# A tree over all structures instead of tokens: moving a text encoder beside an image encoder in one fused kernel

## The chip, the cores and the metric

The kernel runs on one core of one Trainium2 chip. What counts is the device time of one execution in microseconds, the median of several runs. Everything said about single instructions comes from one profiled execution.

## The reference, cut to what matters

A batch of 64 items has a 128x128 picture and 32 text ids each. Both become tokens of 64 numbers, 96 tokens per item, which pass one attention block and one block of experts.

```python
# image: two levels of a 2-D Haar transform, 7 maps, each resized to 8x8, 64 tokens
maps = wavedec2_maps(imgs, 2)
proc = [jax.image.resize(m, (B, 8, 8), method='bilinear') for m in maps]
h_img = stack(proc).reshape(B, 7, 64).transpose(0, 2, 1) @ W + b          # [64, 64, 64]
# text: 2048 structures, each a binary tree of 8 leaves and 7 operators
h = layer_norm(comp_emb[leaf_ids])                                        # [2048, 8, 64]
while h.shape[1] > 1:                                                     # 8 -> 4 -> 2 -> 1
    cat = concatenate([op_emb[op_ids[:, off:off + n]], h[:, 0::2], h[:, 1::2]])
    h = layer_norm(cat @ W_bin + b_bin)
root = h[:, 0]
h_txt = where(struct_indices > 1, root[struct_indices], 0)                # [64, 32, 64]
h = concatenate([h_img, h_txt], axis=1)                                   # [64, 96, 64]
h = h + attention(layernorm(h))     # 3 dilations, windows of 3 tokens, mean, projection
h = h + experts(layernorm(h))       # 8 experts, the 2 best by router logits
```

There are 2048 structures, and also 64 x 32 = 2048 text tokens.

## The kernel before, in words

All instructions stand in an order written out by hand, one list for each engine, with semaphores between them. SP is the queue of loads and stores, POOL is GpSimd.

**Layout.** The item b and a half of the tokens make the partition: tokens 0 to 47 of the 64 items lie in partitions 0 to 63, tokens 48 to 95 in 64 to 127. `hall` holds the 48 token columns, `zall` the normed tokens with 3 columns of halo on each side, `uv` their two projections. The 48 columns are worked in 12 chunks of 4 (`CH`, `NCH`). Image tokens fill the first half and 16 columns of the second, text tokens the other 32 of it.

**Image.** `rows_transformed(q)` multiplies each of a quarter's 16 pictures (stationary, 128x128) with `gt` (32 columns); ACT copies the result to `o1` (`save_o1`). 32 matmuls then transform the columns, DVE gathers the maps in `ya`, PE transposes them to `yt`, and six `embed(i)` matmuls of 512 columns make tokens. Then `biases()` folds the experts' norm offset into `b1` and `br`.

**Text.** Each token's 15 ids are gathered by POOL (16 indirect DMAs, L431) with the token as row index, transposed on PE, written to `idrows` in memory and read back spread over all partitions, 256 tokens at a time (L405, L410). DVE compares them with `iota3` to one-hots (`one_hots(g)`, L1105 and L1107). The tree runs in ten steps, `text(g, ...)`, one list per engine: level one (`x0`) of group g, level two (`x1`) of group g-1, level three (`x2`) of group g-2. Level one is 112 bf16 matmuls with tables `tab` and `opab`, split in three parts each. Each level is then squared on ACT (`sq`), summed on DVE (`ss`), made a root on POOL (`rt`, L444 and L446), scaled on DVE, and transposed on PE for the next level. DVE's last product of a group goes right into `hall` (L1137 to L1145). PSUM bank 4 holds level one's result; ACT copies it to `x1s` so that PE can go on.

**Attention and experts.** After the tree, `norm1(n)` for n = 0, 1, 2 (DVE `stats1`, POOL, ACT `z1_`, PE `transpose1` and `project`, ACT `save_uv`) prepares three chunks, the last chunk first, since its edge is the halo of another. Then come 15 turns. Turn k has the scores and values of chunk k, router and norm of chunk k-1, experts of chunk k-2, and `norm1` of chunk step k+3. In a turn POOL works in this order: `summed`, `norm1`, its third of the values, `last_products(k+1)`, the second norm, `bias`. DVE's scores for dilations 0 and 1 go to `prod`; the third reduction (L1188) reads `plast`, which POOL makes in `last_products`.

## Time and profile before

| what | value |
|---|---|
| median of 3 runs | 475.43 us (475.33 to 476.42) |
| the profiled execution | 479.58 us |
| its span, first to last instruction | 477.8 us |
| mean granted TensorE clock | 0.898 |
| busy: PE, DVE, POOL, ACT | 364.6, 278.6, 218.8, 194.8 us |

A row's line number is that of the kernel; L736 is the helper through which most matmuls are issued, so its rows are told apart by the tiles, written as result<-moving,stationary. An fp32 matmul stands as two instructions. PEld is the load of the stationary operand. "issue" is time in which an engine waited for nothing that the profile shows.

### The profile page before, as it was taken

The numbers are of one execution on the slowest core, as the hardware profiler recorded it, in microseconds if no ns is written. First come the engines' busy times: TensorE is split into PE (matmuls) and PEld (weight loads), VectorE is DVE, ScalarE is ACT, GpSimd is POOL, SyncE is SP. The second block draws the span as 40 slices with busy tenths as digits, with TensorE's granted clock in tenths as the row PEclk, the third lists the DMA queues.
The fourth block names the chain that finished last, engine by engine and source line by source line (L and its number), as shares of the span: only waits on it lengthen the run. The fifth ranks groups of instructions, "written<-read, shape, count | busy, mean of one in ns | idle before, by whom it ended". The sixth has DMA issues, their size and how long they took to land.

```text
span 477.8 us, 7173 instructions
## 1 busy us (share of the span) xinstructions
PE 364.6 (76%) x2484; PEld 230.1 (48%) x2484; DVE 278.6 (58%) x860; ACT 194.8 (41%) x406; POOL 218.8 (46%) x254
## 2 busy tenths in 40 slices
PE   2999987897676245688888879797979888786871
PEld 2988547797665112463434345352525353434320
DVE  1104114565654218667697979788887859495421
ACT  0210311323321253327464837466564616163651
POOL 6701001354353526454474757566574628172332
PEclk9999999778975555778999999999999989799997
DMA  7800134322000000000000000000000000000000
GB/s 235 238 1 0 29 143 167 132 117 87 1 3 0 1 0 0 1 0 1 1 0 12 8 5 13 1 11 1 11 1 13 0 11 3 11 0 12 12 5 16
DMA packets 7943, 15.60 MB, mean 33 GB/s; under 512 B 4004, under 2 KB 6052, under 8 KB 7396
## 3 DMA queue, kind: packets, MB, share of 16 engines
q1 hardware_dynamic: 5698, 14.59, 9.1%
q10 hardware_dynamic: 1698, 0.43, 0.5%
q8 instruction: 19, 0.31, 0.3%
q0 software_dynamic: 512, 0.13, 0.2%
q14 instruction: 16, 0.13, 0.1%
HBM read 13.51 MB, written 1.64 MB: 32 GB/s over the span
## 4 chain that ended last, share of the span: by engine, by line
PE 56%; DVE 15%; ACT 11%; POOL 8%; issue 7%; DMA 1%; SPq 1%; POOLq 0%; DVEq 0%; ACTq 0%
PE PS L736 49%; POOL rt L446 5%; PE PS L953 4%; ACT img L673 3%; DVE img L362 3%; ACT img L681 2%; POOL rt L444 2%; ACT reg L643 2%; DVE reg L1105 1%; DVE img L1273 1%; DVE ss L1122 1%; DMA img<-in_img 1%; PE PS L917 1%; DVE img L358 1%; ACT zall L650 1%
## 5 line engine op out<-in xcount | busy, mean ns | idle before, releaser
L673 ACT ACTIVATE img<-PS,b 128x512 f32<-128x512 f32 x96 | 60.4, 680 | 25.9 <-PE PS L736 25.3
L736 PE MATMUL PS<-z2T,w1g 64*128 64x512 f32 x192 | 54.9, 645 | 17.7 <-ACT img L673 17.7
L736 PE MATMUL PS<-img,ident 128*128 128x256 f32 x216 | 57.1, 425 | 5.8 <-DVE img L362 4.5
L736 PE MATMUL PS<-img,w 128*64 128x512 f32 x192 | 53.3, 635 | 7.0 <-DVE img L1273 7.0
L736 PEld LDWEIGHTS PS<-img,ident 128*128 128x128 f32 x216 | 45.3, 214 | 23.0 <-issue 14.6
L477 POOL TENSOR_SCALAR nm<-mm 128x4 f32<-128x4 f32 x24 | 11.1, 463 | 80.0 <-DVE mm L1230 66.1
L1273 DVE TENSOR_TENSOR img<-PS,wf 128x512 f32<-128x512 f32 x48 | 32.8, 683 | 23.1 <-PE PS L953 23.1
L681 ACT ACTIVATE img<-PS,b2c 128x512 f32<-128x512 f32 x48 | 32.9, 685 | 31.8 <-PE PS L736 31.8
L444 POOL TENSOR_SCALAR rt<-ss 128x8 f32<-128x8 f32 (+2 forms) x24 | 8.2, 342 | 78.4 <-DVE ss L1122 77.2
L736 PE MATMUL PS<-tab,reg 128*128 128x64 bf16 x768 | 34.0, 207 | 8.2 <-DVE img L1107 7.5
L736 PE MATMUL PS<-mv,zT 64*128 64x384 f32 x96 | 30.9, 632 | 12.3 <-ACT reg L643 6.7
L953 PE MATMUL PS<-ident,img 128*128 128x128 f32 x192 | 31.3, 286 | 11.7 <-ACT img L681 11.7
L953 PEld LDWEIGHTS PS<-ident,img 128*128 128x128 f32 x192 | 20.3, 140 | 38.3 <-ACT img L681 24.2
L736 PEld LDWEIGHTS PS<-tab,reg 128*128 128x128 bf16 x768 | 32.6, 108 | 8.8 <-issue 7.9
L736 PE MATMUL PS<-gt,img 128*128 128x32 f32 x128 | 27.7, 401 | 9.0 <-DMA img<-in_img 9.0
L358 DVE TENSOR_TENSOR img<-reg,zall 128x768 f32<-128x768 f32 x24 | 27.9, 1161 | 6.9 <-ACT zall L650 6.9
L736 PEld LDWEIGHTS PS<-gt,img 128*128 128x128 f32 x128 | 27.5, 332 | 9.1 <-issue 8.9
L736 PEld LDWEIGHTS PS<-z2T,w1g 64*128 64x128 f32 x192 | 15.0, 187 | 34.8 <-ACT img L673 30.4
L358 POOL TENSOR_TENSOR plast<-reg,zall 128x768 f32<-128x768 f32 x12 | 24.2, 2017 | 16.2 <-ACT zall L650 16.2
L643 ACT COPY reg<-PS 128x384 f32<-128x384 f32 x48 | 20.6, 481 | 23.8 <-PE PS L736 23.8
L362 POOL TENSOR_TENSOR img<-at,reg 128x768 f32<-128x768 f32 x12 | 25.8, 2152 | 5.6 <-DVE at L1213 5.6
L736 PE MATMUL PS<-opab,img 128*128 128x64 bf16 x224 | 28.1, 212 | 0.0
(162 smaller groups left out, 681.8 us busy)
## 6 DMA issues: line engine op xcount, KB each, us to landing
img<-in_img SPq DMA_DIRECT2D x4, 1024.0 KB, 9.0
ids<-idrows SPq DMA_DIRECT2D x4, 960.0 KB, 4.5
zall<-idrows SPq DMA_DIRECT2D x4, 960.0 KB, 5.2
out<-hall SPq DMA_DIRECT2D x24, 64.0 KB, 2.0
w<-in_w SPq DMA_DIRECT2D x3, 256.0 KB
idg<-in_ids,tok POOLq DMA_INDIRECT x16
wqkvT<-in_wqkvT ACTq DMA_DIRECT2D x1, 144.0 KB
wbd<-in_wemb ACTq DMA_DIRECT2D x8, 2.0 KB
```

The costliest lines, as they stand in the source:

```text
L358: return eng.tensor_tensor(out, u, window(D, zall, k * CH, i, 0), ALU.mult)
L362: return eng.tensor_tensor(products(i), a, window(2 * ND * D, uv, k * CH, i, D * (ND + i)), ALU.mult)
L444: t = n_pw.add(pool.tensor_scalar(out, var, scale, add, ALU.mult, ALU.add))
L446: pool.tensor_tensor(out, out, nh[:, 0:n], ALU.pow).then_inc(done, 1)
L477: n_pw.add(pool.tensor_scalar(nm[:, :], mm[:, :, 0], -1.0, None, ALU.mult))
L643: act.copy(uv[:, bass.ds(chunk_of(n) * CH + HALO + t, 1), :], PS[:, (1, 7)[t % 2], 0:2 * ND * D].unsqueeze(1)).then_inc(uv_saved, 1)
L650: i = act.activation(zall[:, bass.ds(c * CH + t + HALO, 1), :].squeeze(1), hall[:, bass.ds(c * CH + t, 1), :].squeeze(1), ACT.Identity, bi ...
L673: act.activation(hT[:, e % NHT, :, :], PS[:, 2 + e % 2, :].rearrange("p (t n) -> p t n", t=CH), ACT.Gelu, bias=b1[:, e:e + 1]).then_inc(h_ ...
L681: act.activation(y2T[:, q % 2, :], PS[:, 4 + q % 2, :], ACT.Identity, bias=b2c[:, q:q + 1]).then_inc(y2T_saved, 1)
L736: return pe.matmul(out, lhsT, rhs, start=start, stop=stop, skip_group_check=True)
L953: i = pe.transpose(PS[:, 4 + q % 2, P * t:P * t + P], y2T[:, q % 2, P * t:P * t + P], ident[:, :])
L1273: dve.tensor_tensor(split(ybuf[:, q, :]), split(PS[:, 4 + q % 2, :]), w, ALU.mult).then_inc(y_saved, 1)
```

## The change

1. **The tree runs over structures.** The 2048 structures replace the 2048 tokens as its columns, so no ids are gathered. The host hands the ids already in rows; they are cast on DVE, written to memory once, and read back in groups of 256. The roots go to memory (`roots`), and the 16 text columns of `hall` are filled by 16 indirect DMAs, four in each of turns 0 to 3 on POOL. Rows 0 and 1 of the roots are set to zero, which replaces the mask.
2. **Token layout.** Image tokens are columns 0 to 31, text tokens 32 to 47, each kind split over both halves of the partitions. Each kind has halos of its own, copied by ACT (`halo_copies`), in steps n = 0, 1, 8 and 9 of the first norm.
3. **Packed loads.** Constants, tables and weights are three arrays made by the host (88 KB, 296 KB and 1.4 MB), in place of some 40 loads.
4. **The image transform ahead of the tree.** `gt` becomes the stationary operand (32 columns), four pictures at a time the moving one (512 columns), into four partition quarters; the result is copied and transposed back. The embeddings, projection products and biases go into steps 1 to 4 of the tree.
5. **The tree's order.** Level one has two PSUM banks and a two-deep ring of one-hots; the copy `x1s` goes; the last level is scaled by ACT and finished by POOL.
6. **Norms beside the tree.** `stats1`, `norm1` and `z1_` of the first three chunks stand in steps 4 to 6, their transposes, projections and copies in steps 5 to 7.

The diff, cut to its core:

```diff
@@ SP: loads, id rows, roots
+            sp.dma_start(idi[:, :], x["ids"]).then_inc(ld_ids, 16)
+            sp.dma_start(tbl[:, :], x["tbl"]).then_inc(ld_tbl, 16)
             for i in range(4):
                 sp.dma_start(img[:, 16 * i:16 * i + 16, :], x["img"][:, 16 * i:16 * i + 16, :])\
                   .then_inc(ld_img[i], 16)
...
+            sp.dma_start(wts[:, :], x["wts"]).then_inc(ld_wts, 16)
+            sp.dma_start(tok[:, :], x["tok"]).then_inc(ld_tok, 16)
+            def next_ids(g):
+                sp.wait_ge(oh_done, g - 1)
+                load_ids(sp, g)
+            def store_roots(g):
+                sp.wait_ge(fin_ready, g + 1)
+                sp.dma_start(x["roots"][g * GT:g * GT + GT, :].rearrange("(s p) d -> p s d", p=P),
+                             fin[g % 2][:, :, :]).then_inc(roots_written[g % 2], 16)
@@ POOL
-            for s in range(SP):
-                pool.indirect_dma_start(
-                    out=idg[:, s, :], out_offset=None, in_=x["ids"],
...
+            def tree(s):
+                if s >= 3:
+                    finish(s - 3)
+                if s < 8:
+                    root_of(s, 0)
+                if 1 <= s <= 8:
+                    root_of(s - 1, 1)
+                if 2 <= s <= 9:
+                    root_of(s - 2, 2)
+            def gather(some):
+                for i in range(2):
+                    pool.wait_ge(roots_written[i], 16 * (TXT // GT // 2))
+                pool.wait_ge(ld_tok, 16)
+                for j in some:
+                    pool.indirect_dma_start(
+                        out=hall[:, IMG_T + j, :], out_offset=None, in_=x["roots"],
+                        in_offset=bass.IndirectOffsetOnAxis(ap=tok[:, j:j + 1].bitcast(U32), axis=0))\
+                        .then_inc(text_in, 16)
...
                 if has(k, 0, NCH - 2):
                     last_products(k + 1)
+                if k < SP // CH:
+                    gather(range(CH * k, CH * k + CH))
                 if has(k, 0, NCH - 1):
                     apart(pool, var2, k + 1)
...
+            for s in range(STEPS + 1):
+                tree(s)
+                if 4 <= s < 7:
+                    norm1(s - 4)
+            pool.wait_ge(ld_wts, 16)
             for n in range(3):
-                norm1(n)
                 bias(n)
@@ ACT
+            act.dma_start(cst[:, :], x["cst"]).then_inc(ld_cst, 16)
+            act.wait_ge(idb_ready, 1)
+            act.dma_start(x["idrows"].rearrange("(p n) -> p n", p=P), idb[:, :]).then_inc(ids_written, 16)
+            act.wait_ge(ids_written, 16)
+            for g in range(2):
+                load_ids(act, g)
+            def tree(s):
+                if s >= 3:
+                    scale_fin(s - 3)
+                if s < 8:
+                    square(s, 0)
+                if 1 <= s <= 8:
+                    save_zt(s - 1, 0)
+                if 2 <= s <= 9:
+                    save_zt(s - 2, 1)
+                if 1 <= s <= 8:
+                    square(s - 1, 1)
+                if 2 <= s <= 9:
+                    square(s - 2, 2)
...
+            for s in range(STEPS + 1):
+                tree(s)
+                if 5 <= s < 8:
+                    save_zT(s - 5)
+                    save_uv(s - 5, range(CH))
+                if 4 <= s < 7:
+                    z1_(s - 4)
@@ PE
-                for b in range(16):
-                    i = mm(PS[:, q, G8 * b:G8 * b + G8], img[:, 16 * q + b, :], gt[:, :], True, True)
+                for g in range(4):
+                    b = 16 * q + 4 * g
+                    i = mm(PS[G8 * g:G8 * g + G8, q, :], gt, img[:, b:b + 4, :].rearrange("p b w -> p (b w)"), True, True)
+                i.then_inc(s1_done, 1)
+            def rows_turned(q):
+                pe.wait_ge(s1_saved, q + 1)
+                for b in range(4):
+                    i = pe.transpose(PS[:, q, P * b:P * b + P], s1[:, q, P * b:P * b + P], ident)
                 i.then_inc(o1_done, 1)
...
+            def tree(s):
+                if s < 8:
+                    level1(s)
+                if 1 <= s <= 8:
+                    turn1(s - 1)
+                if 2 <= s <= 9:
+                    turn2(s - 2)
+                if 1 <= s <= 8:
+                    level2(s - 1)
+                if 2 <= s <= 9:
+                    level3(s - 2)
+                if s == 0:
+                    columns_turned()
+                if 1 <= s <= 2:
+                    embed(2 * s - 2)
+                    embed(2 * s - 1)
+                if s == 3:
+                    projections()
+                if s == 4:
+                    biases()
...
             def project(n, some):
+                if n == 0:
+                    pe.wait_ge(ffn_ready, 1)
...
+            columns_transformed()
+            pe.wait_ge(tab_ready, 1)
+            for s in range(STEPS):
+                tree(s)
+                if 5 <= s < 8:
+                    transpose1(s - 5)
+                    project(s - 5, range(CH))
@@ DVE
+            def tree(s):
+                if s < 8:
+                    sums(s, 0)
+                if s < 6:
+                    leaf_one_hots(s + 2)
+                if 1 <= s <= 8:
+                    sums(s - 1, 1)
+                if s < 8:
+                    scaled(s, 0)
+                if 2 <= s <= 9:
+                    sums(s - 2, 2)
+                if 1 <= s <= 8:
+                    scaled(s - 1, 1)
+                if s < 6:
+                    op_one_hots(s + 2)
+                if s == 5:
+                    add_biases()
...
+            for s in range(STEPS):
+                tree(s)
+                if 4 <= s < 7:
+                    stats1(s - 4)
```

`STEPS` is 10. On ACT, `yt` is copied in step 0, tokens in steps 1 and 2, `w1g` is scaled in step 3 (it was DVE's), and the projection products are copied in step 4.

## Rows read from the trace of the kernel before

**Rows 1.** Busy time of each engine in six stretches; then granted clock, DMA share, GB/s.
```profile
0.00:44.90 44.90, 33.93 (x174) 32.46 (x174) 10.40 (x34) 5.56 (x6) 18.60 (x24) 1.00 0.41 126
44.90:72.20 27.30, 23.72 (x118) 14.30 (x118) 4.08 (x16) 6.28 (x13) 0.00 (x0) 1.00 0.20 75
72.20:158.00 85.80, 63.31 (x1136) 59.78 (x1136) 46.26 (x101) 22.54 (x48) 34.91 (x48) 0.80 0.19 71
158.00:179.20 21.20, 8.87 (x21) 3.51 (x22) 3.47 (x26) 9.83 (x24) 7.86 (x17) 0.50 0.00 0
103.60:113.20 9.60, 6.57 (x148) 6.08 (x146) 6.05 (x14) 3.27 (x8) 4.43 (x6) 1.00 0.25 104
284.80:307.10 22.30, 18.95 (x92) 9.57 (x88) 18.47 (x60) 12.99 (x28) 13.83 (x15) 1.00 0.03 7
```

**Rows 2.** Timeline of the head: start, length, engine, line, operation; idle before it.
```profile
8.97 20.66 PE L736 MATMUL PS<-gt,img 128*128 128x32 f32 x96 [8.97 <-DMA img<-in_img]
...
20.95 0.35 DVE L1026 BATCH_NORM_STATS2 stc<-comp 128x6 f32<-128x64 f32 x2 [15.50 <-DMA tbr<-in_tb]
...
43.87 1.01 ACT L570 COPY reg<-PS 128x512 f32<-128x512 f32 x1 [12.98 <-PE PS L736]
...
44.93 5.36 PE L736 MATMUL PS<-gt,reg 128*64 128x32 f32 x64 [1.10 <-ACT reg L570]
...
54.17 10.76 PE L736 MATMUL PS<-wbd,yt 64*128 64x512 f32 x12 [0.49 <-ACT yt L588]
...
64.86 3.57 PE L736 MATMUL PS<-fbc,w 64*128 64x1 f32 x16
```

**Rows 3.** Timeline of PE: the same form of level one, early and later.
```profile
73.72 0.83 PE L736 MATMUL PS<-tab,reg 128*128 128x64 bf16 x12
...
104.20 0.51 PE L736 MATMUL PS<-tab,reg 128*128 128x64 bf16 x12
```

**Rows 4.** The image's loads (tile view) and the id rows' (DMA issues, landing).
```profile
L390 SPq DMA_DIRECT2D img<-in_img x4: 432/632/803, 3.4 to 5.2; - x4
...
DMA to landing us min/median/max: 5.5/9.0/12.6
```
```profile
ids<-idrows SPq DMA_DIRECT2D x4, 960.0 KB, 4.5
```

**Rows 5.** The chain of waits through one step of the tree: start, length, what.
```profile
104.63 1.64 POOL rt L446
...
110.69 1.42 DVE reg L1105 x2
...
113.08 0.69 DVE ss L1122
...
114.20 1.64 POOL rt L446
```

**Rows 6.** Timeline: DVE's third reduction of turn 0, and a chunk's transposes and projections.
```profile
183.98 0.94 DVE L1188 TENSOR_REDUCE lg<-plast 128x12 f32<-128x768 f32 x1
...
194.72 0.38 PE L901 MATMUL PS<-ident,zall 128*128 128x128 f32 x2
...
197.04 1.29 PE L736 MATMUL PS<-mv,zT 64*128 64x384 f32 x4 [0.56 <-ACT reg L643]
```

**Rows 7.** Timeline of PE in a full turn: an experts' pair, and four transposes.
```profile
290.47 1.08 PE L736 MATMUL PS<-img,w 128*64 128x512 f32 x4
291.48 0.66 PE L953 MATMUL PS<-ident,img 128*128 128x128 f32 x4
```

**Rows 8.** POOL: its gathers (groups by line), and norm2 of turns 0 and 1.
```profile
L431 POOL DMA_INDIRECT idg<-in_ids,tok x16 | 15.4, 962 | 6.8 <-issue 4.3 <-DMA tok<-in_tok 2.2 <-DVE mvc L1029 0.3
```
```profile
196.79 0.77 POOL L477 TENSOR_SCALAR nm<-mm 128x4 f32<-128x4 f32 x1 [4.03 <-DVE mm L1230]
...
197.63 0.19 POOL L478 TENSOR_SCALAR r<-mm 128x4 f32<-128x4 f32 x1
...
213.93 0.77 POOL L477 TENSOR_SCALAR nm<-mm 128x4 f32<-128x4 f32 x1 [3.12 <-DVE mm L1230]
```

More of the change, by code:

```diff
@@ L56 @@
 NOP = 7
-NID = 16
 SP = 16
@@ L573, in _, with save_tokens, scale_weights @@
-            for q in range(3):
-                save_o1(q)
+                act.copy(o1[:, :, 16 * q:16 * q + 16].rearrange("p j (g b) -> p b g j", g=4),
+                         PS[:, q, :].rearrange("p (b g j) -> p b g j", b=4, g=4)).then_inc(o1_saved, 1)
+            def save_tokens(i):
+                act.wait_ge(emb_done, i + 1)
+                act.copy(hall[:, 8 * i:8 * i + 8, :],
+                         PS[:, 2 + i % 2, :].rearrange("p (j d) -> p j d", d=D)).then_inc(emb_saved, 1)
+            def scale_weights():
+                act.wait_ge(ld_wts, 16)
+                act.activation(w1g[:, :], w1, ACT.Identity, scale=fgc[:, 0:1])
+                act.activation(wrg[:, :], wr, ACT.Identity, scale=fgc[:, 0:1]).then_inc(wg_ready, 1)
@@ L805, in embed, with columns_turned @@
+            def columns_turned():
+                pe.wait_ge(ya_ready, 1)
+                for i in range(4):
+                    last = pe.transpose(PS[0:D, 3, P * i:P * i + P],
+                                        ya[:, 8 * i:8 * i + 8, :].rearrange("p j m -> p (j m)"), ident)
+                last.then_inc(yt_done, 1)
             def embed(i):
-                if i % 4 == 0:
-                    pe.wait_ge(yt_saved, (2, 3)[i // 4])
+                pe.wait_ge(yt_saved, 1)
+                pe.wait_ge(ld_wts, 16)
@@ L1104, in one_hots, with add_biases, leaf_one_hots @@
+                i.then_inc(ya_ready, 1)
+            def add_biases():
+                dve.wait_ge(bias_done, 1)
+                own.add(dve.tensor_copy(br[:, :], PS[:, 3, NE:2 * NE]))
+                dve.tensor_tensor(b1, b1, PS[:, 3, 0:NE], ALU.add).then_inc(ffn_ready, 1)
+            def leaf_one_hots(g):
+                dve.wait_ge(ids_back[g % 2], 16 * (g // 2 + 1))
+                if g >= 2:
+                    dve.wait_ge(x_done[0], g - 1)
                 for c in range(2):
-                    dve.tensor_scalar(onehot[:, c:2 * NLEAF:2, tokens], ids_all[g % 2][:, 0:NLEAF, :],
+                    dve.tensor_scalar(onehot[g % 2][:, c:2 * NLEAF:2, :], ids_all[g % 2][:, 0:NLEAF, :],
@@ L1164, in tiles @@
+            dve.wait_ge(ld_cst, 16)
+            for g in range(2):
+                leaf_one_hots(g)
+                op_one_hots(g)
+            gather_maps()
             def tiles(c):
@@ L1366, with packed @@
     leaf, op = A(L0_txt_leaf_ids), A(L0_txt_op_ids)
+    f32 = np.float32
+    def packed(*parts):
+        out = np.zeros((P, sum(a.shape[1] for a in parts)), f32)
+        c = 0
+        for a in parts:
+            out[0:a.shape[0], c:c + a.shape[1]] = a
+            c += a.shape[1]
+        return out
+    rows = lambda a: np.tile(A(a)[None, :], (P, 1))
+    both = lambda a: cat([a, a], 0)
+    wbin, w1 = A(L0_txt_W_bin), A(L0_ffn_W1).transpose(1, 0, 2).reshape(D, NE * HID)
+    wemb = cat([A(L0_tok_W), A(L0_tok_b)[None, :]], 0)
@@ L1381 @@
-        "iota8": np.tile(np.arange(NE, dtype=np.float32), (P, 1)),
+        "tok": A(x_txt).reshape(B, 2, SP).transpose(1, 0, 2).reshape(P, SP),
+        "ids": cat([leaf, op], 1).T.reshape(NLEAF + NOP, TXT // GT, GT).transpose(1, 0, 2).reshape(P, -1),
+        "cst": packed(np.eye(P, dtype=f32), operators(),
+                      np.stack([np.arange(P), np.arange(P) + P, np.arange(P) % D], 1).astype(f32),
+                      np.tile(np.arange(NE, dtype=f32), (P, 1))),
+        "tbl": packed(comp[0:P], comp[P:], wbin[D:3 * D], wbin[0:D], wbin[2 * D:], A(L0_txt_b_bin)[None, :],
+                      A(L0_txt_op_emb).T,
+                      rows(L0_txt_gamma), rows(L0_txt_beta),
+                      both(A(L0_txt_gamma)[:, None]), both(A(L0_txt_beta)[:, None])),
@@ L1382 @@
+        "wts": packed(A(L0_attn_Wqkv).reshape(ND, D, 3, D).transpose(3, 0, 2, 1).reshape(D, -1), A(L0_attn_Wproj),
+                      rows(L0_attn_bproj), both(w1), A(L0_ffn_W2).transpose(1, 0, 2).reshape(HID, NE * D),
+                      both(A(L0_ffn_Wr)), both(A(L0_ffn_gamma)[:, None]), both(A(L0_ffn_beta)[:, None]),
+                      A(L0_ffn_br)[None, :], A(L0_ffn_b1).T, A(L0_ffn_b2).reshape(NE // 2, 2 * D).T,
+                      wbd.reshape(D, 8 * D)),
     }
```

715 lines of the change are left out of this document (292 added, 423 removed).

## The prediction, made before the changed kernel was run

> **What bounds the kernel now.** I read the stages first [rows 1]. From 0 to 44.9 us the image's first transform and the tables run, to 72.2 the second transform, the embedding and the bias sums, to 158.0 the tree, to 179.2 the norms and projections of three chunks; then come twelve turns of 22.3 us and their ends. In a full turn TensorE is busy 18.95 of 22.3 us, and the change leaves it alone. So the question is when turn 0 can start.
>
> The head is TensorE's own time [rows 2]: 96 image instructions of 0.215 us (the last quarter's 32 follow the tables), 64 for the columns in 5.4 us, 12 for six embeddings at 1.79 us each, 16 for the biases. The granted clock reads 1.00 there, but the same 12 matmuls of level one take 0.83 us at 73.7 and 0.51 at 104.2 [rows 3]; I read the head, embeddings too, as 1.2 GHz whatever the column says. The image itself lands by 5.2 + 12.6 = 17.8 us [rows 4] and isn't the limit.
>
> The tree is not TensorE's [rows 5]: the chain through one step of 9.57 us (104.63 to 114.20) is POOL's three roots one after another, DVE's four instructions on the roots' rows, the next one-hots (110.69 to 113.08), the sum of squares, and POOL again. In that step PE is busy 6.57 us, DVE 6.05, POOL 4.43, ACT 3.27 [rows 1]. The norms ahead of turn 0 are a plain chain at 1.2 GHz: three chunks in 21.2 us, and DVE's third reduction, the first point that needs POOL too, starts at 183.98 [rows 6].
>
> **The head after the change.** The 25 small loads become packed ones, so the table work no longer waits until 20.95 us for the last of them [rows 2]. I put the tables' end on PE at 12 us: a packed load by 5, about 7 of the same small instructions. The id rows now go out and return twice ahead of the tree, beside the image: 2 x 4.5 us of transfers [rows 4] on queues that share the same engines, so the last quarter lands at 17.8 + 9 = 27, between 18 (they fit in gaps) and 27. The 1.4 MB of weights stands behind it on SP's queue and is first needed by the embeddings, after 50 us: hidden.
>
> The image transform is turned round: 16 matmuls with 512 columns moving and only 32 columns loaded, in place of 128 pairs bound by loading 128 columns. The trace has no such matmul. Nearest are the experts' pairs, 512 columns into two halves of the array: 1.08 us for two at 2.4 GHz [rows 7], 0.53 each, about 1.07 at 1.2 GHz; the bound from above is an embedding's 1.79 each. I take 4.3 us a quarter, as the pairs overlap in the same way. With 16 transposes of about 0.28 (four take 0.66 at 2.4 GHz, little of it the last one's drain [rows 7]; doubled): PE ends at 12 + 17.2 + 4.5 = 34; by the DMA it ends at 27 + 4.3 + 1.2 = 32.5. One copy of 1.0 us and the 64 column instructions as before (5.4) [rows 2] give 40 us for the first tree matmul, against 72.3. Ends: 37, and 12 + 16 x 1.79 + 4.5 + 6.4 = 51.5.
> The Trainium skill (TensorEngine Tiling (Array Packing), Theoretical Speedup) says that up to 32 columns allow up to four tiles at once. By it a quarter would cost one matmul, and the forecast would be some 2 us lower; rows 7 show two tiles giving less than a factor of two, and I go by the rows.
>
> The embeddings (4 full ones, not 6), the biases and the 12 projection products now stand inside the tree's steps, as do ya's copies. w1g's scaling moves from DVE (2.4 us, hidden) to ACT, where a step has over 3 us spare.
>
> **The tree's steps.** Removed: the copy x1s, the mask, the addition into hall; level one has two banks, so it need not wait for its own norm. The work of a step stays: PE 6.57; DVE 6.05 less about 1.3; POOL 4.43 plus two small products (about 0.9); ACT 3.27 less 0.6 plus 0.7. In the new order DVE makes one-hots two steps ahead while POOL takes roots, so the largest, PE, should set 6.6 us a step, where before it was 9.57. Bounds: 6.6, and 9.6 if a chain remains.
> Adding up from 40: steps 0 and 1 with both of their waits, the slow start and two embeddings 14; step 2 with two embeddings 8.3; step 3 with the projection products 8.1; step 4 with the biases at 2.4 GHz 9.1. Steps 5 to 7 each carry a transpose and four projections, 3.6 us by turn 0's (194.7 to 198.3) [rows 6]. Beside them, in step 5, two waits are new. ACT's norm of chunk 0 stands ahead of square(5,0) and waits for DVE's stats1, which is last in DVE's step 4, and for POOL: about 2.8 us; level one is done but its squares, and so level two behind them, are late. And project(0) waits for ffn_ready, which DVE gives last in its step 5: about 3 us, with level one of step 6 queued behind it on PE. I take 16, 12 and 11 us for these three steps. Steps 8 and 9 have no level one to hide behind: 8 us to DVE's last sum. Then POOL owes the last root, finish(7), three biases and its first product before DVE's third reduction can go: 7.6 us. The sum is 94.1; I add 3 because the tree of before had a granted clock of 0.80 on average [rows 1]. The third reduction starts at 137 in place of 184: 47 us gained.
>
> **The turns.** In turns 0 to 3 POOL issues four gathers each between its product for the next turn and the second norm; what is behind them is that norm, and ACT's z2 and PE's transpose2 wait for it. A gather is 0.96 us and 0.30 of issue [rows 8]: 5.0 us for four. POOL is idle there for 4.0 us in turn 0 and 3.1 in turn 1 [rows 8], so 1 to 2 us show per turn, up to 6 in all; ACT and PE have some slack: 3. Below nothing isn't possible. The halo copies on ACT in turns 5 and 6 (0.3 to 0.7 each, mostly in ACT's idle time): 1. SP's root stores are 64 KB each, behind the last id loads, and the last one precedes the first gather by over 4 us: nothing; without that cover some 2 us.
>
> The sum: 477.8 - 47 + 3 + 1 = 434.8 of span. The profiled execution took 479.6 in all, the median of the runs is 475.4, 4.1 below it: 479.6 - 43 - 4.1 = 432.4, so 432 us.
>
> **Rivals.**
> - The step stays near 9.6. For it: ACT and POOL now have longer orders, with scale_fin ahead of square and finish ahead of the root. Against: their sums are 3.4 and 5.3 us. Six full steps by 3 us: 450.
> - The image products do not overlap: first tree matmul at 51.5, so 443. Against it: rows 7.
> - PE runs the tree at 1.2 GHz: 6.6 becomes over 12 a step, 33 us more, 465. For it: 0.80 in the tree, 0.50 behind it; against: PE is now busier.
> - The gathers are slowed by DVE. A POOL tensor_scalar of 128x4 takes 0.77 us where DVE is at work beside it and 0.19 otherwise [rows 8]. Were each of the 16 gathers held by the same 0.58: 9 us more, 441. The Trainium skill (SBUF — State Buffer, SBUF: two separate sides) has a rule for this: a DMA issued from GpSimd can't have its descriptors written while DVE is in a two-port mode. The gathers of before ran nearly without DVE, so they can't show it.
> - The other side: the gathers in the turns cost so much that the kernel is slower. Against 43 us gained, 16 gathers would have to take (16 + 43)/16 = 3.7 us each instead of 1.26, as about 16 us are covered by POOL's idle time, with norm2 waiting each time. Nothing in the trace is near it.
> - Better than the sum: no waits in step 5 and the gathers covered: 420.
>
> **How the numbers follow.** The forecast, 422 to 443: 0.55. Steps unchanged 0.12; image serial 0.10; slowed gathers 0.10; slow clock 0.05; slower than before 0.04; better 0.04. Nearly all cases lie on one side. From 418 to 452 I leave out the slow clock, the other side and the edges. Within 0.3% is about what a measurement of this kernel can tell from no change: 0.01. Faster 0.95, slower 0.04.
>
> **What would show it.** The first level-one matmul near 40 us; 32-column image matmuls of about 1.07 us cadence; ids landing before PE needs them; steps 1 to 4 at about 6.6 us beside their inserts, with PE idle under 1 us; in step 5 ACT waiting for POOL's nm, and PE's project waiting for DVE; turn 0's first DVE product near 130; the POOL row of gathers at 0.96 us, and norm2 right behind them; full turns still 22.3 us. I am wrong if PE waits in each step for DVE or ACT, if the image lands much after 27 us, or if PE's forms show the slow level through the tree.

## The result: 420.6 us, against 475.4 before

| | before | changed |
|---|---|---|
| median (range), four runs each, one chip | 475.38 us (475.08 to 476.42) | 420.62 us (418.98 to 421.84) |
| ratio, 95% interval | 1 | 0.8842 (0.8809 to 0.8876) |
| profiled execution, its span | 479.58, 477.8 us | 418.98, 417.2 us |
| mean granted clock | 0.898 | 0.928 |
| third reduction of turn 0 starts | 183.98 us | 125.26 us |

The kernel is faster by 55 us; 43 were forecast. In six later runs beside the experiments the changed kernel took 420.59 us (418.1 to 423.6). Its runs scatter by 3 to 6 us, those of before by 1 to 6. Ratios are of the fast runs alone, without those more than 1.5% above the fastest of their kernel or, like one of 445.1 us, at a lower granted clock (0.80), while medians are of all runs. The two profiled executions differ by more than the medians: the one of before lies 4.1 us above its median, that of the changed kernel 1.6 us below.

The page of the changed kernel: busy time by engine, then two rows over 40 slices of 10.4 us (granted clock in tenths; GB/s moved):
```profile
PE 315.7 (76%) x2382; PEld 187.6 (45%) x2382; DVE 258.8 (62%) x802; ACT 197.5 (47%) x424; POOL 225.5 (54%) x272
...
PEclk9999998669955879999999999999999899999997
...
GB/s 272 427 265 32 171 104 103 8 9 2 12 13 2 13 6 7 12 3 17 11 13 0 15 0 7 8 0 13 2 14 0 14 0 13 0 14 1 13 14 13
```
The stages answer [rows 1]. Columns: stretch, length, busy time (count) of PE, PEld, DVE, ACT and POOL, granted clock, DMA share, GB/s:
```profile
0.00:29.60 29.60, 15.71 (x134) 8.61 (x134) 9.71 (x29) 7.99 (x10) 2.86 (x11) 1.00 0.84 317
29.60:68.90 39.30, 35.95 (x728) 32.06 (x726) 20.00 (x39) 13.72 (x32) 21.74 (x27) 0.96 0.34 125
68.90:98.70 29.80, 23.67 (x307) 19.07 (x307) 10.54 (x41) 13.81 (x36) 15.04 (x28) 0.71 0.03 7
98.70:117.90 19.20, 13.32 (x193) 10.78 (x192) 3.81 (x10) 9.92 (x29) 10.21 (x20) 0.92 0.05 11
117.90:125.30 7.40, 0.00 (x0) 0.00 (x0) 3.65 (x5) 0.52 (x2) 6.48 (x8) 0.50 0.04 9
208.50:230.70 22.20, 18.85 (x90) 9.48 (x89) 18.56 (x62) 12.91 (x29) 13.68 (x16) 1.00 0.03 6
```
The last row is a full turn: 22.2 us with 18.85 of PE, against 22.3 and 18.95. The gain lies ahead of turn 0: the first tree matmul starts at 29.6 in place of 72.2, and head, tree and norms together end 58.7 us earlier.

The head, in the timeline (start, length, engine, line, operation; idle before it and what ended that), against [rows 2]:
```profile
15.50 1.96 PE L785 MATMUL PS<-wg,zcT 64*128 64x64 f32 x8 [5.81 <-ACT zcT L619]
17.39 3.64 PE L785 MATMUL PS<-img,cst 128*32 128x512 f32 x16
22.01 1.30 PE L785 MATMUL PS<-img,cst 128*32 128x512 f32 x8
23.82 1.06 PE L785 MATMUL PS<-img,cst 128*32 128x512 f32 x8
27.54 2.15 PE L785 MATMUL PS<-cst,zall 128*64 128x32 f32 x64 [1.29 <-ACT zall L599]
29.62 0.82 PE L785 MATMUL PS<-tab,reg 128*128 128x64 bf16 x12
```
The records count two instructions to a matmul of fp32, so x8 is a quarter of the pictures: four matmuls, each to 32 partitions of its own. The first two quarters take 3.64 us together, the third 1.30 and the last 1.06. The 64 instructions of the columns take 2.15 us, not the 5.36 of [rows 2]. From step 1 on an embedding takes 0.99 us (1.98 for the four instructions of two), not 1.79: PE is at its 2.4 GHz level by then, while the tree's first twelves still take 0.82 us.

What the head waits for: the write of the id rows and the image's loads (DMA issues with size and median us from issue to landing; the tile view of the image), then the longest wait of ACT from 0 to 30 us (in all, times, longest):
```profile
idrows<-idb ACTq DMA_DIRECT2D x1, 60.0 KB, 9.4
img<-in_img SPq DMA_DIRECT2D x4, 1024.0 KB, 11.5
...
DMA to landing us min/median/max: 8.3/11.5/15.4
```
```profile
ACT L619 <- DMA idrows<-idb: 13.8, 1, 13.8
```
The image's last quarter was issued by 3.1 us, so it was there by 18.5. The 60 KB write took 9.4 us beside it. ACT, which had issued it and stood in the wait for it, copied the tables only afterwards, at 15.08 us, behind a load of its function table of 1.28 us that starts at 13.78; PE waited 5.81 us for that copy.

Starts of level one of groups 0 to 7: 29.62, 34.75, 44.02, 52.50, 59.97, 68.95, 86.85 and 98.67 us. Steps 2 and 3 are 8.48 and 7.47 us; less the embeddings and projection products inserted in them (1.98 and 0.96 us, PE's rows of 4 and 24 instructions) both are 6.5 us, where before a step was 9.57 [rows 5]. The windows of these two steps show PE nearly full: idle 0.47 us in each (8.48 - 8.01, 7.47 - 7.00).
```profile
44.02:52.50 8.48, 8.01 (x147) 6.47 (x146) 4.37 (x9) 3.19 (x7) 4.08 (x5) 1.00 0.30 119
52.50:59.97 7.47, 7.00 (x168) 6.64 (x167) 3.50 (x7) 3.63 (x9) 4.98 (x8) 1.00 0.39 133
```
Step 5, 17.9 us long, is the largest piece left (timelines of PE, POOL, ACT and DVE):
```profile
70.19 0.73 PE L785 MATMUL PS<-tab,reg 128*128 128x64 bf16 x12
...
71.17 0.23 POOL L508 TENSOR_SCALAR nm<-mm 128x4 f32<-128x4 f32 x1 [1.12 <-DVE mm L1222]
...
73.11 1.43 ACT L700 ACTIVATE zall<-hall,nm,r 128x64 f32<-128x64 f32 x4 [5.74 <-POOL nm L513]
74.58 0.72 ACT L707 COPY zall<-zall 64x192 f32<-64x192 f32 x2
75.32 0.52 ACT L651 ACTIVATE fin<-PS,rt 128x64 f32<-128x64 f32 x2
75.73 0.60 ACT L634 ACTIVATE sq<-PS 128x512 f32<-128x512 f32 x1
...
76.36 0.69 DVE L1172 TENSOR_REDUCE ss<-sq 128x8 f32<-128x512 f32 x1 [5.35 <-ACT sq L634]
...
76.86 0.45 PE L785 MATMUL PS<-wg,z1T 128*128 128x64 f32 x2 [2.23 <-ACT z1T L641]
...
82.67 1.65 PE L785 MATMUL PS<-mv,zT 64*128 64x384 f32 x4 [1.84 <-DVE wts L1147]
```
ACT stands in the norm of chunk 0 until POOL has nm, then copies halos and scales a root; only at 75.73 does it take group 5's squares. DVE waits 5.35 us for them. PE waits 2.23 us for z1T and 1.84 for the biased weights that DVE adds last in its step. The slow level is there before these waits: the twelves of level one take 0.51 us up to 69.8 and 0.83 from 70.8 to 73, while PE has had no wait since 64.6 and has the biases of step 4 (18 matmul instructions of one column, 66.5 to 68.7 us) just behind it. The two calls of projections take 1.65 and 2.03 us in step 5, 0.92 and 1.29 later. In the tile view of nm, two waits of ACT for it sum to 6.2 us.

The gathers, against [rows 8]: the group by line, one of turn 0, and the norm behind them (timeline).
```profile
L491 POOL DMA_INDIRECT hall<-roots,tok x16 | 16.5, 1030 | 4.3 <-issue 4.0 <-DVE mm L1281 0.3
```
```profile
138.26 0.94 POOL L491 DMA_INDIRECT hall<-roots,tok  x1 [0.30 <-issue]
139.24 0.25 POOL L508 TENSOR_SCALAR nm<-mm 128x4 f32<-128x4 f32 x1
...
199.00 1.59 POOL L491 DMA_INDIRECT hall<-roots,tok  x1 [0.30 <-DVE mm L1281]
```

### The profile page after: what moved, and what is told of

Its sections match the earlier page's. It is cut to its first block, busy times and chain, and to the rows that moved or that the text cites. A ratio compares the mean times of both kernels' runs of the same rounds, so it can differ in the third digit from the quotient of the medians.

```text
span 417.2 us, 6878 instructions
## 1 busy us (share of the span) xinstructions
PE 315.7 (76%) x2382; PEld 187.6 (45%) x2382; DVE 258.8 (62%) x802; ACT 197.5 (47%) x424; POOL 225.5 (54%) x272
## 4 chain that ended last, share of the span: by engine, by line
PE 53%; ACT 16%; DVE 15%; issue 6%; POOL 6%; DMA 3%; ACTq 0%; POOLq 0%; DVEq 0%
PE PS L785 47%; PE PS L1022 5%; DVE img L371 4%; ACT img L723 4%; ACT img L731 3%; POOL rt L453 2%; DMA idrows<-idb 2%; DVE img L1324 2%; ACT reg L688 2%; ACT img L715 2%; ACT sq L634 1%; DVE v L1290 1%; PE PS L986 1%; ACT z1T L641 1%; ACT zT L682 1%
## 5 line engine op out<-in xcount | busy, mean ns | idle before, releaser
L785 PE MATMUL PS<-img,cst 128*128 128x256 f32 (+1 forms) x248 | 62.0, 476 | 14.3 <-DVE img L371 13.0
L723 ACT ACTIVATE img<-PS,wts 128x512 f32<-128x512 f32 x96 | 60.4, 680 | 25.0 <-PE PS L785 24.4
L785 PEld LDWEIGHTS PS<-img,cst 128*128 128x128 f32 (+1 forms) x248 | 45.4, 202 | 31.3 <-issue 23.1
L785 PE MATMUL PS<-img,wts 128*64 128x512 f32 x192 | 51.8, 618 | 8.6 <-DVE img L1324 8.6
L1324 DVE TENSOR_TENSOR img<-PS,wf 128x512 f32<-128x512 f32 x48 | 32.8, 683 | 22.8 <-PE PS L1022 22.7
L731 ACT ACTIVATE img<-PS,wts 128x512 f32<-128x512 f32 x48 | 32.9, 686 | 27.0 <-PE PS L785 27.0
L508 POOL TENSOR_SCALAR nm<-mm 128x4 f32<-128x4 f32 x24 | 10.1, 422 | 58.6 <-DVE mm L1281 46.6
L1022 PE MATMUL PS<-cst,img 128*128 128x128 f32 x192 | 31.3, 286 | 12.0 <-ACT img L731 12.0
L1172 DVE TENSOR_REDUCE ss<-sq 128x8 f32<-128x512 f32 (+2 forms) x24 | 11.1, 462 | 44.6 <-ACT sq L634 44.4
L785 PE MATMUL PS<-mv,zT 64*128 64x384 f32 x96 | 27.9, 567 | 13.7 <-ACT reg L688 6.7
L1022 PEld LDWEIGHTS PS<-cst,img 128*128 128x128 f32 x192 | 20.3, 140 | 38.6 <-ACT img L731 24.6
L688 ACT COPY reg<-PS 128x384 f32<-128x384 f32 x48 | 20.6, 481 | 22.2 <-PE PS L785 22.2
L453 POOL TENSOR_TENSOR rt<-rt,nh 128x8 f32<-128x8 f32 (+2 forms) x24 | 29.2, 1217 | 2.0
L371 DVE TENSOR_TENSOR img<-at,reg 128x768 f32<-128x768 f32 x24 | 28.3, 1222 | 0.4
```

The costliest lines, as they stand in the source:

```text
L371: return eng.tensor_tensor(products(i), a, window(2 * ND * D, uv, k * CH, i, D * (ND + i)), ALU.mult)
L453: pool.tensor_tensor(out, out, nh[:, 0:n], ALU.pow).then_inc(done, 1)
L508: n_pw.add(pool.tensor_scalar(nm[:, :], mm[:, :, 0], -1.0, None, ALU.mult))
L688: act.copy(uv[:, bass.ds(slot(chunk_of(n) * CH) + t, 1), :], PS[:, uv_banks(n)[t % 2], 0:2 * ND * D].unsqueeze(1)).then_inc(uv_saved, 1)
L723: act.activation(hT[:, e % NHT, :, :], PS[:, 2 + e % 2, :].rearrange("p (t n) -> p t n", t=CH), ACT.Gelu, bias=b1[:, e:e + 1]).then_inc(h_ ...
L731: act.activation(y2T[:, q % 2, :], PS[:, 4 + q % 2, :], ACT.Identity, bias=b2c[:, q:q + 1]).then_inc(y2T_saved, 1)
```

## The experiments

Each is the changed kernel but for the edit. All ratios are against the kernel before; the changed one's is 0.8842 here and 0.882 (0.8782 to 0.8859) in its second set of runs. "Third reduction" is the start of DVE's third reduction of turn 0, 125.26 us in the changed kernel. A second profile of the same kernel has it at 127.09, with 10.1 us for step 4 and 16.6 for step 5 in place of 9.0 and 17.9, so a difference of 1 to 2 us between two profiles shows nothing by itself.

**The image's products on one set of 32 columns.** All four matmuls of a quarter go to the same 32 partitions. Three quarters of the image's features are left out by it (those banks are cleared).
```diff
-                    i = mm(PS[G8 * g:G8 * g + G8, q, :], gt,
+                    i = mm(PS[0:G8, q, :], gt,
```


> The changed kernel, but the four image matmuls of a quarter all write the same 32 partitions (three quarters of the image features are left out, and the values are not the reference's; DVE clears the four banks first). Theory A (four column tiles at once are what made the head short): a quarter's four matmuls take 3.4 us at 2.4 GHz and 6.8 at 1.2, the first level-one matmul moves from 29.6 us to 37 or later, the time rises by 6 to 15 us. Theory B (the head is set by loads and by ACT's wait): under 3 us more.


Measured: 431.81 us (430.88 to 432.38), ratio 0.9077 (0.9018 to 0.9136). Timeline of PE:
```profile
16.89 9.42 PE L785 MATMUL PS<-img,cst 128*32 128x512 f32 x16
...
26.82 3.62 PE L785 MATMUL PS<-img,cst 128*32 128x512 f32 x8
...
39.14 0.52 PE L785 MATMUL PS<-tab,reg 128*128 128x64 bf16 x12
```
A quarter takes 3.62 us in place of 1.06, a factor of 3.4, and the tree starts 9.5 us later; the kernel gives back 11. So the four matmuls of a quarter do run beside each other when they write to different 32 partitions.

**The order of the head.** Three edits: ACT's copy of the tables ahead of its wait for the id rows; the weights' load behind the first ids that return; the biases first in DVE's step 5.
```diff
+            act.wait_ge(zct_done, 1)
+            act.copy(zcT[:, :, :], ...)
             act.wait_ge(ids_written, 16)
...
+            sp.wait_ge(ids_back[0], 16)
             sp.dma_start(wts[:, :], x["wts"]).then_inc(ld_wts, 16)
...
             def tree(s):
+                if s == 5:
+                    add_biases()
```


> Three edits to the changed kernel: ACT copies zcT ahead of its wait for the id rows; SP loads the weights only when the first group of ids is back; DVE adds the biases at the start of step 5. Theory A (the head hangs on ACT, which waits for the id rows' write until 12.9 us while PE waits for zcT): the tables are done by 12 us, the image products start with their loads, the first level-one matmul comes 3 to 5 us earlier, and step 5 loses its 1.8 us wait: 4 to 7 us less. Theory B (loads set the head: the ids' return at 23 and 25 us): under 2 us less, or only what the later weights free.


Measured: 415.07 us (410.13, 412.64, 417.5 and 418.24, too far apart for a ratio) against the changed kernel's 420.6; third reduction at 118.78, 6.5 earlier. Timelines:
```profile
9.79 0.36 ACT L589 COPY zcT<-PS 64x256 f32<-64x256 f32 x1 [4.47 <-PE PS L812]
...
12.11 3.44 PE L786 MATMUL PS<-img,cst 128*32 128x512 f32 x16
...
17.91 1.06 PE L786 MATMUL PS<-img,cst 128*32 128x512 f32 x8 [0.19 <-DMA img<-in_img]
...
24.90 0.82 PE L786 MATMUL PS<-tab,reg 128*128 128x64 bf16 x12
```
The tables are copied 5.3 us earlier and the tree starts 4.7 us earlier; PE now waits only 0.19 us for the image. The wait for the id write did set the start. Level one of groups 4, 5 and 6 starts at 57.17, 66.16 and 81.05 us: step 5 is 14.9 us instead of 17.9 (16.6 in the second profile) and step 6 11.1 instead of 11.8, while steps 0 to 3 are 1.9 longer in all. The biases in front thus take 2 to 3 us out of step 5. The traces show a slower clock level there, not an edit's wait: the first three twelves of group 2 take 0.82 to 0.83 us, and step 1's two embeddings 2.49. The same is seen in the run with all gathers behind the tree, whose edit doesn't touch this part and whose steps 1 and 2 take 10.5 and 10.4 us in place of 9.3 and 8.5.

**DVE's old order in a step.** All sums first, then the products, then the one-hots.
```diff
                 if s < 8:
                     sums(s, 0)
-                if s < 6:
-                    leaf_one_hots(s + 2)
                 if 1 <= s <= 8:
                     sums(s - 1, 1)
-                if s < 8:
-                    scaled(s, 0)
                 if 2 <= s <= 9:
                     sums(s - 2, 2)
+                if s < 8:
+                    scaled(s, 0)
                 if 1 <= s <= 8:
                     scaled(s - 1, 1)
+                if s < 6:
+                    leaf_one_hots(s + 2)
```


> Only DVE's order in a step goes back to that of before: all three sums, then the scalings, then both one-hots. Theory A (DVE's order is what lets PE set the step): DVE then sits idle while level two and three run on PE and while POOL takes its roots, and steps 1 to 6 grow from about 7 to 8 us towards 9 or 10; 8 to 15 us more. Theory B (the second PSUM bank for level one and the two-deep one-hots are enough): under 3 us more.


Measured: 419.91 us (418.57 to 421.39), ratio 0.8834 (0.8799 to 0.887): no difference. Steps 2 and 3 take 8.5 and 7.5 us. The order alone is worth nothing, which speaks against my reason for the shorter step. DVE's timeline in this run, then in the kernel before, shows what is left of the difference:
```profile
53.45 0.69 DVE L1172 TENSOR_REDUCE ss<-sq 128x8 f32<-128x512 f32 x1 [1.78 <-ACT sq L634]
55.82 0.80 DVE L1172 TENSOR_REDUCE ss<-sq 128x4 f32<-128x256 f32 x2 [1.68 <-ACT sq L634]
56.53 0.68 DVE L1180 TENSOR_TENSOR z<-PS,rt 128x512 f32<-128x512 f32 x1
```
```profile
113.08 1.20 DVE L1122 TENSOR_REDUCE ss<-sq 128x8 f32<-128x512 f32 x3
115.87 0.69 DVE L1132 TENSOR_TENSOR z<-x1s,rt 128x512 f32<-128x512 f32 x1 [1.59 <-POOL rt L446]
```
Before, DVE made the three sums in one go and then waited 1.59, 1.18 and 0.63 us for POOL's three roots. Here level one's sum comes 2.4 us ahead of the other two, and its root is ready when DVE wants it.

**Old order, and the roots' last product back on DVE.** finish is DVE's again instead of ACT's scaling and POOL's two products.
```diff
-                if s >= 3:
-                    scale_fin(s - 3)
...
+                if 2 <= s <= 9:
+                    finish(s - 2)
```


> DVE has its old order again and also its old work at the end of a group: it scales the last level, multiplies and adds in place of ACT and POOL, ahead of the next one-hots. The old order alone cost nothing. Theory A (what tied the step of before was DVE waiting for POOL's third root ahead of the one-hots): the wait is back, one-hots come 2 us later, but they are made two groups ahead of their use, so PE sees little of it: 0 to 4 us more. Theory C (the last product on DVE is what set 9.57 us): steps 2 to 6 of 9 us or more, 8 us more.


Measured: 425.56 us (423.44 to 426.8), ratio 0.8957 (0.8897 to 0.9017), third reduction at 129.47: about 5 us lost. Steps 1 to 3 don't grow (level one of groups 1 to 4 at 34.86, 43.40, 51.88, 59.34); steps 4 and 5 take 10.0 and 20.9 us. With the old order alone they take 9.0 and 20.1, so most of step 5's growth is the order's; the product on DVE adds about 1 us in each of steps 4, 5 and 6.

**One bank for level one.** As before the change, a group waits until DVE has read the one ahead; the copy x1s stays away.
```diff
-                if g >= 2:
-                    pe.wait_ge(z_done[0], g - 1)
+                if g >= 1:
+                    pe.wait_ge(z_done[0], g)
```


> Level one has a single PSUM bank again, without the copy x1s, so level one of a group waits until the group before is normed. Theory A (the second bank is what lets PE run on): level one ends, then 4.5 us of squares, sums, root and scaling pass of which 3.3 are covered by levels two and three; each of steps 1 to 7 grows by 1 to 2 us, 7 to 14 in all. Theory B (banks don't matter): under 2 us.


Measured: 425.83 us (422.48 to 427.33), ratio 0.8931 (0.8861 to 0.9001), third reduction at 130.38. Timeline of PE at group 1:
```profile
38.01 0.63 PE L785 MATMUL PS<-tab,reg 128*128 128x64 bf16 x12 [4.61 <-DVE z L1180]
```
The wait is 4.61 us for group 1, but three of them sum to only 6.1 from 28 to 65 us: later groups hardly wait. Steps 2 and 3 are 8.5 us both, so step 3, with 7.5 in the changed kernel, has grown by 1.0; step 0 has by 4.9. The second bank is worth 4 to 5 us, most of it at the start.

**Norms and projections behind the tree.** norm1, stats1, z1, transpose1, project and their copies for three chunks run after the last step.
```diff
             for s in range(STEPS + 1):
                 tree(s)
-                if 4 <= s < 7:
-                    norm1(s - 4)
...
+            for n in range(3):
+                norm1(n)
```


> The norms, transposes and projections of the first three chunks go back behind the tree. Theory A (my ledger): steps 5 to 7 lose 10.4 + 4.3 + 3.5 = 18 us of inserts and waits, and 21 us of a bare chain at 1.2 GHz come back behind the tree, less the 5 us that POOL's finish(7) and biases needed there anyway: 0 to 4 us more, so this part of the change is worth little. Theory B (the norms are hidden in the tree for nothing but PE's 3.6 us each): about 10 us more.


Measured: ratio 0.9002 (0.8945 to 0.906), 7.6 us more than the changed kernel's by (0.9002 - 0.8842) x 475.6; the three runs in it took 426.3 to 430.5 us. Windows of its profile, the last one step 6, then PE in that step and the third reduction:
```profile
70.20:91.00 20.80, 18.79 (x417) 18.06 (x417) 8.54 (x18) 6.81 (x19) 13.16 (x23) 0.92 0.06 14
91.00:132.60 41.60, 20.72 (x82) 11.59 (x81) 10.84 (x37) 16.94 (x45) 18.51 (x33) 0.54 0.02 5
78.24:85.28 7.04, 5.98 (x145) 5.74 (x144) 3.15 (x8) 2.42 (x7) 5.68 (x9) 1.00 0.05 13
```
```profile
83.41 0.44 PE L783 MATMUL PS<-wg,z1T 128*128 128x64 f32 x2 [1.06 <-ACT z1T L640]
...
132.56 0.94 DVE L1236 TENSOR_REDUCE lg<-plast 128x12 f32<-128x768 f32 x1
```
Without the norms the levels one of groups 5 to 7 start at 70.22, 78.24 and 85.28, the last of them 13 us ahead of the changed kernel's. But then 41.6 us follow with PE half idle at a granted clock of 0.54. Interleaving costs 13 us in the tree and saves 21 behind it.

Two things are seen here that the changed kernel hides. Step 5 takes 8.0 us at a granted clock of 0.79 with no norm in it: the slow level behind step 4's biases doesn't come from the norms' waits. And step 6, at the fast level and with nothing beside the tree, takes 7.04 us, not 6.5. PE waits 1.06 us in it for z1T, whose copy stands on ACT behind the scaling of a last root (81.88 us) for which ACT waited 3.16 us on POOL.

**Embeddings and projection products ahead of the tree**, in one piece with the biases, in place of steps 0 to 4.
```diff
             columns_transformed()
+            columns_turned()
+            for i in range(4):
+                embed(i)
+            projections()
+            biases()
             pe.wait_ge(tab_ready, 1)
```


> The changed kernel with the embeddings, projection products and biases ahead of the tree again. Theory A (they cost PE the same time in either place, but ahead of the tree at 1.2 GHz, with PE waiting for ACT's copies and for the weights, which land at 24 us): about 3.4 + 1 + 2.2 us leave steps 1 to 4 and 8 to 12 come in ahead: 2 to 6 us more. Theory B (inside the steps they hide PE's waits for the norms): 7 us or more.


Measured: 429.4 us (423.54 to 432.9), ratio 0.8929 (0.8889 to 0.897); the tree starts near 44.7, the third reduction at 139.25 in the profiled execution, which was the longest of its runs. Placing them in the steps gains 5 us by the ratios, 9 by the medians. Timeline of PE ahead of the tree:
```profile
31.55 7.19 PE L781 MATMUL PS<-wts,yt 64*128 64x512 f32 x8 [0.67 <-ACT yt L629]
```
Four embeddings take 7.19 us there, 1.8 each, against 1.98 for two in the steps: the slow level costs 3.2 us on them alone. Steps 3 and 4, bare in this run, take 7.0 us each. In the changed kernel step 2 holds 1.98 us of embeddings and takes 8.48, step 3 holds 0.96 of products and takes 7.47: a step hides some 0.5 us of what stands in it. Group 5's level one, with no biases ahead of it, runs at 0.51 us a twelve, not at 0.83. Where the biases stand in step 4 the slow level follows them, but biases aren't needed for it, as group 2 runs at 0.83 here, and no run moves them alone.

**No gathers.** SP loads plain rows of the roots in their place; the text tokens are not the reference's.
```diff
-                    pool.indirect_dma_start(
-                        out=hall[:, IMG_T + j, :], out_offset=None, in_=x["roots"], ...)
+                    pass
...
+            for j in range(SP):
+                sp.dma_start(hall[:, IMG_T + j, :], x["roots"][P * j:P * j + P, :])
```


> The 16 gathers are left out: SP fetches 16 blocks of roots with plain loads in place of the rows that the ids name, so the text tokens are not the reference's; bytes are the same and POOL has no gather. Theory A (by the trace, norm2 of turn 0 came 0.6 us later and the other turns lost nothing): 0 to 1 us less. Theory B (my sum: 3 us show): 2 to 4 us less. Theory C (GpSimd's gathers are held by DVE): 5 us or more.


Measured: 419.9 us (418.19 to 421.67), ratio 0.8842 (0.8776 to 0.8908). The interval is 3 us wide to either side; closer is the trace, in which the third reductions of turns 0 and 4 lie 80.2 us apart here and in the changed kernel. Sixteen gathers cost nothing that can be measured in the turns.

**All gathers behind the tree.**
```diff
+            gather(range(SP))
             for n in range(3):
                 bias(n)
...
-                if k < SP // CH:
-                    gather(range(CH * k, CH * k + CH))
```


> The changed kernel with all 16 gathers on POOL right behind the tree, ahead of the three biases. It prices a gather where nothing covers it. Theory A (0.96 and 0.30 of issue each): 20 us for 16, and 2 to 4 us for the wait until the last roots are written: 19 to 24 us more. Theory B (part hides under DVE's first scores): 12 to 16 us more.


Measured: 444.85 us (442.14 to 446.51), ratio 0.9327 (0.9292 to 0.9362), 24 us more. POOL's group, and the first of them in the timeline:
```profile
L491 POOL DMA_INDIRECT hall<-roots,tok x16 | 15.4, 962 | 7.2 <-issue 4.6 <-DMA roots<-fin 2.6
```
```profile
126.73 1.23 POOL L491 DMA_INDIRECT hall<-roots,tok  x1 [2.60 <-DMA roots<-fin]
```
Sixteen by 0.96 + 0.30 are 20 us, and 2.6 of waiting for the last stored roots come on top. The same gathers are free in the turns' gaps and cost their full length on the path.

**A version that beats both.** The order of the head as above, and two further moves: POOL takes turn 0's last product behind the last root but ahead of finish(7) and the biases; ACT's norm stands a step later, behind the squares of level one and the copies of the tree's transposes.
```diff
             for s in range(STEPS + 1):
+                if s == STEPS:
+                    last_products(0)
                 tree(s)
...
+                if 5 <= s < 8:
+                    z1_(s - 5)
                 if 1 <= s <= 8:
                     square(s - 1, 1)
...
-                if 4 <= s < 7:
-                    z1_(s - 4)
```


> The kernel with the head's order mended (fourth experiment), and two more edits: POOL makes the product that DVE's third reduction of turn 0 waits for ahead of finish(7) and the three biases, and ACT's z1_ of chunks 0 to 2 stands behind square(s,0) and the copies of the transposes in the next step. Theory A (these waits are on the path): DVE's wait of 3.7 us before its third reduction goes and steps 5 and 6 lose 2 to 3 us of idle PE; with the head's 4.7, 9 to 12 us less than the changed kernel: 409 to 412. Theory B (POOL's late work then holds the roots and the gathers of turn 0): half of it comes back, 413 to 416.


Measured: 407.09 us (404.17 to 411.19), ratio 0.8528 (0.8492 to 0.8563), 13.5 us below the changed kernel's runs beside it. Timelines of ACT, POOL and DVE:
```profile
73.50 0.60 ACT L635 ACTIVATE sq<-PS 128x512 f32<-128x512 f32 x1 [3.38 <-PE PS L786]
...
74.72 1.44 ACT L703 ACTIVATE zall<-hall,nm,r 128x64 f32<-128x64 f32 x4
```
```profile
112.88 1.80 POOL L367 TENSOR_TENSOR plast<-reg,zall 128x768 f32<-128x768 f32 x1
...
116.39 0.94 DVE L1239 TENSOR_REDUCE lg<-plast 128x12 f32<-128x768 f32 x1
```
ACT no longer waits for nm. Step 5 is 12.2 us, where the head's three edits alone left 14.9 and the changed kernel had 17.9. The profiled execution, the longest of its six runs, has the third reduction at 116.39, 8.9 us ahead of the changed kernel's; the head's edits alone gave 6.5 of these. Its steps 1 and 2 run in part at the slow level and take 12.0 and 10.5 us. The two moves were not tried apart.

## Why the forecast came out 12 us too long

The median, 420.6 us, is within the 418 to 452 that I had named, but below the 422 to 443 that the sum itself was to cover. The forecast of the span was 434.8 us, and 417.2 were measured. The 17.6 us divide so: head 10.4, tree 1.5, turns 5.9 (17.8 with the rounding). Of them 4.1 are the height of before's profile above its median, which I had taken off at the end, and 1.6 the depth of the new one below its own; 12 are left.

**The head, 40 us forecast, 29.6 measured: the image quarter's cost and the image's landing are the steps that failed.** For a quarter I took 4.3 us, four by 1.07, the half of a pair's 1.08 in [rows 7] doubled for 1.2 GHz. Four quarters so came to 17.2 us; they took 3.64 + 1.30 + 1.06 = 6.0. Two things were wrong in the term. I gave each matmul half a pair's price, yet four took 1.06 us, no more than the pair. One set of columns gives the serial price, 3.62, so four overlap by a factor of 3.4. The level was wrong too: one of those serial matmuls takes 0.905 us (3.62 / 4), near the 0.99 that an embedding takes at 2.4 GHz and half of its 1.79 at 1.2, so the last quarters ran at the higher one. The Trainium skill (TensorEngine Tiling (Array Packing), Theoretical Speedup) allows four tiles with up to 32 columns, and I had put it aside for the rows. The trace bears the rule out, less the factor between 3.4 and 4. The 2 us at which I put the rule's effect were too few, as my sum took the later of two ends: 34 by PE and 32.5 by the image, landing at 27. Cheap quarters alone would have left the landing in charge, 27 and some 2 us of work behind it, so 36 for the head; an early landing alone would have left PE's 34 and the 40. The image was there by 18.5: the id rows came back behind it without delaying it. Only the two misses together open the gap that was measured. The columns' 64 instructions were a further miss, 5.4 forecast and 2.15 measured; the level gives a factor of two of it, and the rest was not looked into.

One term was off in the other direction. The tables ended at 17.4, not 12, since ACT stood in the wait for the id write, which I had costed as traffic (4.5 us a transfer) and not as something that ACT's next instruction is queued behind. The experiment on the head's order recovers 4.7 us of these 5.4. Without this wait the head is 24.9 us there. (The 128 image instructions of before are 64 matmuls, not the 128 pairs of my text; the sum doesn't rest on it.)

**The tree, 94.1 + 3 forecast, 95.6 measured.** By steps: 0 and 1 with 14.4 (14 forecast), 2 with 8.5 (8.3), 3 with 7.5 (8.1), 4 with 9.0 (9.1), 5 with 17.9 (16), 6 with 11.8 (12), the rest to DVE's last sum 19.2 (19), the tail 7.4 (7.6). That the number is so near is in part luck. A full step comes to 6.5 us only by taking off what stands in it; bare steps take 7.0, with PE waiting 1.06 of them on the chain through POOL and ACT, so the step isn't quite PE's. And the reason I gave for the short step fails: DVE's new order alone changes nothing. The second bank and the roots' last product off DVE are worth 4 to 5 us each, but in neither experiment do the middle steps return to 9.6; the most is the 1.0 us that step 3 gains with one bank.

What makes the middle step short stays open. No run undoes the copy, the mask and the addition into hall (about 1.3 us of DVE), nor two edits that I had not named. PE issues level one in one piece ahead of the transposes; before, it issued six of its eight nodes, then the transposes that wait for DVE, then the last two. And ACT squares level one ahead of its copies of the transposes; before, behind them. The lines of DVE under its old order speak for these two, since level one's sum comes 2.4 us ahead of the others there although DVE's order is that of before. That is read from traces and not shown by a run.

**The two waits of step 5** are there as forecast: ACT's for nm with 5.7 us where I said 2.8, PE's for the biases with 1.8 where I said 3. ACT's was larger because it begins as soon as the copies of mv are out, at 67.4, while DVE, which follows POOL's roots of step 4 (to 70.1), gives the statistics at about 71 and POOL's four instructions take until 73.1. With the biases in front step 5 falls from 17.9 to 14.9 us, and with the norm behind the squares in the faster version to 12.2. The 5.7 us of waiting for nm were thus worth some 2.7, since part of it lies beside DVE's and PE's work. The allowance of 3 us for a slower clock was used up in this step and the next, where level one's 12 instructions took 0.83 us and not 0.51.

**The turns, +4 forecast, -1.9 measured.** The gathers show 0.3 us in all by the distances between third reductions and nothing in the run without them: they filled POOL's idle time, and the norm behind them came 0.7 us late in turn 0 without anything waiting for long. The halo copies cost 1.0, as forecast. The distance from the third reduction of the eleventh turn to that of the twelfth is 3 us shorter (24.0 to 21.1), because a dip of the granted clock in the profile of before (0.86 in this stretch, against 1.00) has no counterpart. That is no effect of the change: the second profile of the changed kernel has 22.8 us for this distance, and the run with one bank 24.0. Without it the turns cost some 1.3 us more; the 3 us for the gathers are the term that failed here.

**The rivals.** Steps near 9.6: no, 6.5 beside an insert and 7.0 bare. Image products in sequence: no, though that is what one set of columns gives. Tree at 1.2 GHz throughout: no; granted clock 0.96 from 29.6 to 68.9, but 0.71 in the stretch of steps 5 and 6. Gathers slowed by DVE: the Trainium skill (SBUF — State Buffer, SBUF: two separate sides) has a GpSimd DMA held up while DVE is in a two-port mode. The sixteen took 0.96 us each behind the tree and 1.03 on average in the turns, with one of 1.59: 0.07 us each, where this rival had 0.58. That the one long gather was held by DVE is not shown. Gathers that eat the gain: no, not even when all are on the path (24 us of 55). "Better than the sum", put at 420 us, comes nearest in its number, but by another way: the gathers were covered, yet the waits of step 5 were there, and the head gave the rest.

## What to carry to other kernels

Price a matmul of 32 columns by how many stand beside each other on different columns of the array: four in a row cost little more than one, and the price of a pair is no bound for it. When a DMA is issued and awaited by a compute engine, its price is the time for which the instructions behind the wait are late, not its share of the queues. Work interleaved into a pipeline's order should stand behind what the pipeline's next stage waits for: with the norm moved behind the squares and the biases to the front, the step that holds both fell from 17.9 (16.6 in the second profile) to 12.2 us.

## What the runs showed of the hardware that was not expected

- Four fp32 matmuls of 128x512 onto four sets of 32 columns: 1.06 us together; onto one set: 3.62 us.
- A write of 60 KB took 9.4 us from issue to landing, beside loads that moved 272 and 427 GB/s in the first two slices; in the kernel before, with its many small loads, these slices had 235 and 238.
- PE fell to the 1.2 GHz level at about 70 us (0.83 against 0.51 us for 12), behind 18 one-column matmul instructions of the biases and with no gap in its work. The run without norms beside the tree fell at the same place in its order, so the norms' waits are not the cause; the run with the biases ahead of the tree did not fall there. In the changed kernel the slow level is seen again from 77 to 90 us, behind the waits of step 5.
